# Two of the first loads of a decoder kernel issued from ScalarE's DMA queue instead of SyncE's

**Trace summary.** The page is one execution under the profiler, slowest core; times in us unless marked ns, Lnnn a source line. Parts: engine busy times, 40 slices in busy tenths (PEclk is TensorE's granted clock), DMA queues, the critical chain, the costliest instruction groups (busy, mean ns, idle before and its releaser), DMA issues.

```text
span 432.6 us, 9127 instructions; the slowest of 8 cores (430.4 to 432.6 us)
## 1 busy us (share of the span) xinstructions
PE 420.7 (97%) x3190; PEld 394.9 (91%) x3190; DVE 331.3 (77%) x776; ACT 303.0 (70%) x778; POOL 124.2 (29%) x165
## 2 busy tenths in 40 slices
PE   8999999999999999999999999999999999999994
PEld 8899999999998999999999999889889889899893
DVE  2798877787978888888999799989998665545036
ACT  3689686579675688798878886989799754232240
POOL 0236222003010435044071075314472422505000
PEclk9999999999999999999999999999999999999999
DMA  7935321340411076516560639046570641000001
GB/s 205 317 113 170 123 98 50 111 152 8 148 48 51 11 185 190 130 48 155 179 170 0 148 100 253 3 118 176 120 215 34 196 145 50 0 2 2 0 34 64
DMA packets 18173, 46.75 MB, mean 108 GB/s; under 512 B 2768, under 2 KB 3792, under 8 KB 18128
## 3 DMA queue, kind: packets, MB, share of 16 engines
q1 hardware_dynamic: 18128, 46.17, 36.9%
HBM read 32.53 MB, written 1.05 MB: 78 GB/s over the span
## 4 chain that ended last, share of the span: by engine, by line
PE 80%; DVE 10%; DMA 4%; issue 2%; SPq 2%; ACT 2%; DVEq 0%; ACTq 0%
PE job L286 47%; PE out L838 8%; PE probsT L821 7%; PE scores L286 5%; PE probsT L286 5%; PE scores L789 3%; PE scores L811 2%; DMA rows_sb<-in_acts 2%; PE job L664 2%; DVE scores L1220 2%; DVE pT_lo L1233 2%; DMA pack<-nat 2%; SPq L647 1%; DVE nat L1165 1%; ACT probs L974 1%
## 5 line engine op out<-in xcount | busy, mean ns | idle before, releaser
L286 PE MATMUL job<-region,ring 128*128 128x256 f32 x960 | 125.8, 285 | 1.1 <-DVE region L1044 0.9
L286 PEld LDWEIGHTS job<-region,ring 128*128 128x128 f32 x960 | 118.6, 191 | 2.4 <-DVE region L1044 1.1
L1054 POOL TENSOR_TENSOR ring<-stage,ring 128x1024 fp32r<-128x1024 f32 x25 | 60.2, 2419 | 69.5 <-ACT ring L910 69.4
L1233 DVE TENSOR_TENSOR pT_lo<-probsT,pT_hi 128x512 fp32r<-128x512 f32 x96 | 64.8, 682 | 8.4 <-ACT pT_hi L982 7.6
L982 ACT ACTIVATE pT_hi<-probsT 128x512 fp32r<-128x512 f32 x96 | 56.7, 600 | 16.3 <-PE probsT L821 8.3
L974 ACT ACTIVATE probs<-scores,neg_max 128x256 f32<-128x256 f32 x128 | 59.4, 475 | 6.3 <-DVE neg_max L1220 4.4
L821 PE MATMUL probsT<-ident,probs 128*128 128x128 f32 x384 | 56.3, 273 | 0.0
L1092 POOL COPY inv_rep<-inv_sum 128x512 f32<-128x512 f32 x16 | 12.8, 797 | 137.9 <-DVE inv_sum L1229 117.9
L1220 DVE CUSTOM_DVE_ANT_0 scores<-scores,mask_add 128x256 f32<-128x256 f32 x128 | 51.4, 441 | 0.1
L286 PE MATMUL job<-ring,region 128*128 128x256 f32 x384 | 51.2, 285 | 0.0
L286 PEld LDWEIGHTS job<-ring,region 128*128 128x128 f32 x384 | 47.7, 191 | 0.6 <-DVE nat L1165 0.2
(11 more groups left out here) (148 smaller groups left out, 738.8 us busy)
## 6 DMA issues: line engine op xcount, KB each, us to landing
stage<-in_w SPq DMA_DIRECT2D x47, 512.0 KB, 3.9
pack<-nat SPq DMA_DIRECT2D x96, 128.0 KB, 2.4
rows_sb<-in_rows SPq DMA_DIRECT2D x3, 768.0 KB, 7.0
stage<-in_acts SPq DMA_DIRECT2D x4, 512.0 KB, 4.8
rows_sb<-in_acts SPq DMA_DIRECT2D x2, 512.0 KB, 11.6
x<-in_x SPq DMA_DIRECT2D x2, 512.0 KB, 12.2
out<-x SPq DMA_DIRECT2D x3, 256.0 KB, 2.0
rows_sb<-in_w SPq DMA_DIRECT2D x1, 512.0 KB, 10.5
```

Of the source, the lines that this page charges most:

```text
L286: mm = pe.matmul(out, lhs[a], rhs[b], start=first and n == 0, stop=last and n == 2)
L1054: ins = eng.tensor_tensor(lo[:, rest], raw[:, rest], hi[:, rest], ALU.subtract)
L1233: dve.tensor_tensor(pT[1][:, g % 2, :, :], two(probsT_ps[g % 2]), pT[0][:, g % 2, :, :], ALU.subtract).then_inc(s_pT_lo, 1)
```

**Timings so far.**

- median of 3 runs: 433.9 us (433.88 to 434.33)
- time of the profiled execution: 434.39 us
- its span, slowest core (core 4): 432.6 us
- spans of the 8 cores: 430.4 to 432.6 us
- granted TensorE clock of the 8 cores: 0.996 to 0.999 of full
- PE busy: 420.7 us (97%)
- PEld, DVE, ACT, POOL busy: 91%, 77%, 70%, 29%
- chain that ended last: PE 80%, DVE 10%, DMA 4%, issue 2%, SPq 2%, ACT 2%

**Computes.**

```python
# x, ctx: (16, 256, 512) f32; all layers in f32
def L0(h, kv):                                   # 16 heads of 64
    n = h * rsqrt(mean(h * h) + 1e-6) * norm_w   # RMS norm of the queries' input only
    q, k, v = heads(n @ wq), heads(kv @ wk), heads(kv @ wv)
    return h + merge(softmax(q @ k.T) @ v) @ wo

def L1(t, enc):                                  # 16 heads of 32
    x = layernorm(t + mha(t, t))                 # self-attention
    x = layernorm(x + mha(x, enc))               # cross-attention
    return layernorm(x + relu(x @ w1.T + b1) @ w2.T + b2)

out = L1(L0(x, ctx), ctx)
```

**Modification.** The transfers of p2 (q0) and p3 (xT0) leave SyncE's list and are issued by ScalarE, as the first things that it does; their places and their semaphores stay. SyncE issues p0, p1, cols, p4, x0, p5, p6, p7 and x1 in the order that they had.

```diff
-FIRST_LOADS = "p0 p1 cols p2 p3 p4 x0 p5 p6 p7 x1"
+FIRST_LOADS = "p0 p1 cols p4 x0 p5 p6 p7 x1"
+ACT_LOADS = (2, 3)
...
+        def piece_source(p):
+            kind, n = PIECES[p]
+            if kind in ("xT", "cT", "cT2"):
+                return acts[n, 0 if kind == "xT" else 1]
+            else:
+                return w[W_NAMES.index((kind, n))]
...
                 place, loaded, _ = stage_of(p)
-                sp.dma_start(place, src).then_inc(loaded, 16)
+                sp.dma_start(place, piece_source(p)).then_inc(loaded, 16)
...
+            for p in ACT_LOADS:
+                place, loaded, _ = stage_of(p)
+                act.dma_start(place, piece_source(p)).then_inc(loaded, 16)
             p = 0
             for e in SCHEDULE:
                 if e[0] == "piece":
```

**Predicted.** The prediction took the kernel's beginning to be bound by transfers: k0's lateness starts the queries' job 2.4 us later, little is caught up, so 2.1 us were taken, giving 436.0 us, range 432.9 to 437.3.

**Effect.** Run time went up by 0.93%.

The kernel became slower: the ratio to the kernel before is 1.0093, 95% interval 1.0075 to 1.011. That is about 4.0 us (0.0093 of 434.06, the median of before over six runs); the interval is 3.3 to 4.8 us. Single executions took 438.02, 438.68 and 439.14 us, 4.0 to 5.1 us above that median. Three more, of 471 to 486 us, in which the cores of one die ran at a lower clock for long stretches, are left out of the ratio. The profiled execution took 438.02 us, its span on the slowest core, now core 0, is 436.2 us.

The account below looks back on a forecast made before the run.

Parts of the forecast that it names:

- the engines were full and a second queue brought no bandwidth worth naming: First loads: DMA engines busy 0.86 of their time at 243 GB/s, so a second queue only changes who shares it.
- the even sharing that the prediction assumed: First loads: cT0 and q0 land together near 8.2 us, k0 and xT0 near 12.5; k0 loses about 4 us.
- the prediction's strongest way to a faster kernel: First loads: two queues fill the idle 0.14, xT0 lands 0.9 us sooner, 433.0 us; chance of over 0.2% faster 0.17.
- the sum: First jobs: keys' job, 3.09 us long, starts near 14.2, queries' job behind it near 17 instead of 14.61: 2.4 us.
- the forecast start of the queries' job: Queries' job: starts near 17 us, behind the late keys' job, where it started at 14.61 before.
- catching up: After the first jobs: TensorE is 97% busy, so little is recovered; of 2.4 us lost, 2.1 us were taken.

**Why the prediction was wrong in size and right in direction.**

The prediction was slower by 2.1 us, 436.0 us in a range up to 437.3; measured were 4.0 us more.

The main cause of the outcome: the keys' weights, which the first job needs, landed late because the queries' weights and the first input shared the DMA engines with them. TensorE stood still for 2.0 to 3.0 us waiting for them (2.64 in the slowest core), and its clock fell to half during the job that followed. With 62 instead of 40 multiplications by the identity in front of the job, so that TensorE stood still for at most 1.2 us, the clock stayed full and the changed kernel took 1.0053 of the time before instead of 1.0093. So the lateness is about 2.3 us of the 4.0 and the fall of the clock about 1.7, with 1 us of uncertainty; the trace gives 1.48 us for the fall, as that is how much longer the job lasts.

That the engines were full and a second queue brought no bandwidth worth naming: right. From 2 to 14 us they moved 276 GB/s instead of 275, as means of the cores. The context input, which has no piece ahead of it, landed later (taken up at 7.31 us instead of 6.05 in the slowest cores), since it now shared. The Trainium skill, "DMA: Bandwidth & Descriptors", section "Queues, rings and completion order", says that SyncE's and ScalarE's queues are rings on the same 16 engines and that each engine takes turns between the queues that have work; the trace agrees, as the two queues' first pieces landed together, at 7.3 and 7.7 us, and their second pieces too, at 11.1 and 11.6.

So the even sharing that the prediction assumed is right. The times that it set on it were too late: the keys' weights near 12.5 us, and the keys' job 1.7 us behind them, near 14.2. They landed at 11.07 us (issued at 1.17, 9.90 under way), and the job started at 12.56. The first input did land earlier, at 11.6 us instead of 12.55, as the prediction's strongest way to a faster kernel assumed (0.9 us sooner); that was worth nothing, because ScalarE and VectorE split the pieces in the plan's order, behind the late keys' weights.

The step that failed is the sum: it took the keys' job at its old length of 3.09 us. The job started after a standstill of 2.64 us and took 4.63, with the granted clock at 0.50 from 14 to 16 us. This term, 1.5 us on the path, is missing from it. That the forecast start of the queries' job, near 17 us, was missed by only 0.6 (17.61) is luck: the keys' job started 1.6 us before its forecast, and so the two errors cancel (14.2 and 3.09 make 17.3, 12.56 and 4.63 make 17.2). What the forecast is short of at that point is smaller things: the 17.3 was written as near 17, and the identity multiplications between the two jobs, which put the start 0.4 us later, are not in the sum. Luck too is that the kernel without the fall of the clock is 2.3 us slower, close to the 2.1 forecast. Two more terms are too small: the prediction took off 0.3 us for catching up, of which there was none, and it reckoned from the core whose queries' job was the latest before, at 14.61 us. Slowest core against slowest that job started 3.0 us late, but as a mean of the cores 3.41. The half microsecond between the trace's 3.48 and the ratio's 4.0 lies within the ratio's interval.

The Trainium skill, "TensorE: Matmul & The Clock Gate", section "HAM oscillation — how this bites in real kernels", describes a wait for a transfer after which the array starts its next work at the low clock. The trace agrees that the low clock follows such a wait, with 12 matmuls in 2 us where the kernel with more warm-up ran 19; but here the job began at the full clock, which fell 0.5 to 1.5 us later.

In the kernel before, the warm-up ended just as the job began (the wait before the job was 0.1 us in seven of eight cores), while the keys' weights had been ready a little earlier. So 0.9 us of their lateness was hidden by the warm-up (they are taken up 3.39 us later and the job starts 2.51 us later, as means of the cores), and the rest became a standstill. The prediction counted the job's late start as lost time, but not what the clock does after it.

That little of it is caught up: right, and stronger than said. The delay was 3.41 us at the queries' job and 3.48 at the last matmul, as means of the cores.

That a loss of this kind needs no second queue was shown by changing over the second and third load on SyncE's queue alone: the kernel then took 1.0061 of the time before, with the same standstill and, in six of eight cores, the same fall of the clock. With the keys' weights on ScalarE's queue beside the context input, the keys' job started almost when it had (0.34 us later), but the kernel still took 1.004 of the time before, because the queries' weights then landed late, at 11.74 us instead of 10.53, and their split had the first input's behind it.

Left open is how the 2.3 us divide between the order of landing and the sharing itself; the reordered kernel and the changed one differ by 0.003 of the time, and part of that is the clock. How the clock chooses the cores in which it falls is open too.

**What to carry to other kernels.**

Where the first loads keep the DMA engines full, a second queue changes only who lands when: here the consumer, which takes the pieces in a fixed order, was served best by one queue in that order, better than by either arrangement with two. Where warm-up work ends just as the first operands land, a change that moves the landing should move the warm-up with it, or the wait may be paid again as half clock in the job behind it. When a wait in front of TensorE grows, price the job after it at both clock levels.

**What was unexpected of the hardware.**

A standstill of TensorE of 2 to 3 us was enough to bring the clock down in the job of 24 matmuls behind it: they took 4.63 us instead of 3.09. Its length alone does not tell whether the clock falls: in the kernel with the two loads changed over, the wait from the start of the last warm-up matmul to the job was 2.12 and 2.34 us in the two cores that kept full clock, and 1.97 to 2.82 in the six that did not. In the two, the clock had risen to full later than in the six, at 6.9 and 7.2 us against 4.8 to 6.0; but in the changed kernel a core in which it rose at 7.1 us saw it fall all the same, so this is a lead and not a rule.
